# First expert stage: the shared blocks of all four token chunks ahead of the routed ones, in plain fp32

### What is the reference?

```python
probs = softmax(xf @ router_w + router_b)
tw, ti = top_k(probs, 8)                      # of 64 experts
tw = tw / sum(tw)
for e in range(64):                           # routed, H = 32
    h = silu(xf @ W1[e] + B1[e]) @ W2[e] + B2[e]
    acc += sum(where(ti == e, tw, 0))[:, None] * h
shared = sum over 2 experts of silu(xf @ SW1 + SB1) @ SW2 + SB2    # H = 256
x = layernorm(xf + acc + shared)
```

### What was edited?

The 16 shared steps (four chunks, four blocks) form a list of their own, `dense1`, and run ahead of all routed steps. Their products are one plain fp32 matmul each, on the weights and tokens as loaded and with the SiLU's output unsplit; each chunk's sum and the summed shared bias are added to `X` on VectorE (`dense_add`). The 64 routed steps follow, in order of chunks, with three fp32r matmuls per product as before. The logits stand behind the first three shared products; the top 8 are found before the exponential, which then handles the 8 peaks as well; the routing weights are split into halves before they are turned, so that each turned group needs one copy. GpSimd splits all four token chunks and the routed weights only; ScalarE rounds the selection matrix. The bias product takes 128 rows (the weights' halves against the bias twice).

```diff
-    a["m1_b2"] = np.concatenate([x["L0_ffn_b2"], x["L0_ffn_sb2"]])
+    a["m1_b2"] = np.tile(x["L0_ffn_b2"], (2, 1))
+    a["m1_sb2"] = x["L0_ffn_sb2"].T
 ...
-        shared, routed = list(range(KB1, NB1)), list(range(KB1))
 ...
-        steps1 = [(c, kb) for c in (0, 1) for kb in shared] + [(c, kb) for c in (0, 1) for kb in routed]
-        steps1 += [(c, kb) for c in (2, 3) for kb in shared + routed]
 ...
-        w_groups = [KB1] + list(range(0, KB1, 4))
 ...
+        routed = list(range(KB1))
+        dense1 = [(c, kb) for c in range(NCH) for kb in shared]
+        steps1 = [(c, kb) for c in range(NCH) for kb in routed]
+        dense_bank = (3, 4, 7, 3)
 ...
+        w_groups = list(range(0, KB1, 4))
 ...
             sp.wait_ge(y_ready, NG)
+            sp.dma_start(sel1_raw, dram["sel1"].rearrange("p (a b) -> p a b", b=128)).then_inc(sel_in, 16)
             sp.dma_start(m1_w2, dram["m1_w2"].rearrange("p (a b) -> p a b", b=128)).then_inc(late_in, 16)
-            sp.dma_start(sel1_f, dram["sel1"].rearrange("p (a b) -> p a b", b=128)).then_inc(late_in, 16)
 ...
+            def dense_in(n):
+                c, kb = dense1[n]
+                pe.wait_ge(normed, c + 1)
+                if n >= 3:
+                    pe.wait_ge(dense_silu, n - 2)
+                pe.matmul(bank[n % 3][:, :], w1_plain[:, kb], X[:, tok(c)], start=True, stop=True).then_inc(dense_up, 1)
+            def dense_out(n):
+                c, kb = dense1[n]
+                if n == 0:
+                    pe.wait_ge(late_in, 16)
+                if kb == KB1 and c == 2:
+                    pe.wait_ge(normed, NCH)
+                if kb == KB1 and c == 3:
+                    pe.wait_ge(dense_added, 1)
+                pe.wait_ge(dense_silu, n + 1)
+                pe.matmul(bank[dense_bank[c]][:, :], m1_w2[:, kb], hid[n % 3], start=(kb == KB1), stop=(kb == NB1 - 1))\
+                    .then_inc(dense_down, 1)
 ...
             def turn(g):
                 if g == 0:
                     pe.wait_ge(cw_ready, 1)
+                    pe.wait_ge(dense_added, 2)
                 if g >= 2:
                     pe.wait_ge(cwt_split, g - 1)
                 for t in range(4 * g, 4 * g + 4):
-                    ins = pe.transpose(bank[3 + g % 2][:, 128 * (t % 4):128 * (t % 4) + 128],
-                                       cw2[:, t].rearrange("p a e -> p (a e)"), const(K_ID, 128))
+                    ins = pe.transpose(bank[4 + g % 2][:, 128 * (t % 4):128 * (t % 4) + 128],
+                                       cw2[:, t].bitcast(f32).rearrange("p a e -> p (a e)"), const(K_ID, 128))
                 ins.then_inc(cwt_ready, 1)
 ...
                 if n < 3:
-                    pe.wait_ge(soft_in, 1)
-                if n >= 3:
+                    pe.wait_ge(dense_silu, len(dense1) - 2 + n)
+                else:
                     pe.wait_ge(silu_done, n - 2)
 ...
-                product(pe, bank[n % 3][:, :], [w[:, kb] for w in w1_halves], x_halves[c % 2], True, True)\
+                product(pe, bank[(n + 1) % 3][:, :], [w[:, kb] for w in w1_halves], x_halves[c], True, True)\
                     .then_inc(up_ready, 1)
 ...
+                if n == 0:
+                    pe.wait_ge(cwt_split, NCH)
+                    pe.wait_ge(sel_cast, 1)
+                if n == 2:
+                    pe.wait_ge(dense_added, NCH)
+                if n >= 3:
+                    pe.wait_ge(scaled, n - 2)
+                pe.matmul(bank[spread_bank[n % 3]][:, :], sel1[:, kb, :], cw_halves[:, tok(c)],
+                          start=True, stop=True).then_inc(spread_ready, 1)
 ...
-                    pe.matmul(bank[6 + c % 2][:, :], wts["m1_b2"][:, :], cwt[0:E1 + ES, tok(c)],
+                    pe.matmul(bank[6 + c % 2][:, :], wts["m1_b2"][:, :], cw_halves[:, tok(c)].bitcast(f32),
                               start=False, stop=True).then_inc(m1_out, 1)
 ...
             for n in range(3):
-                up(n)
+                dense_in(n)
+            logit(0)
+            logit(1)
+            ND = len(dense1)
+            for n in range(ND):
+                if n + 3 < ND:
+                    dense_in(n + 3)
+                dense_out(n)
+                if n == ND - 4:
+                    turn(0)
+                    turn(1)
+                if n == ND - 3:
+                    turn(2)
+                    turn(3)
+                if n >= ND - 3:
+                    up(n - (ND - 3))
 ...
             weights(0)
             weights(1)
-            chunk(0)
-            chunk(1)
-            for n in range(POOL1):
-                low_half(pool, n)
-            pool.tensor_copy(sel1, sel1_f).then_inc(sel_cast, 1)
-            for g in range(2, len(w_groups)):
-                weights(g)
-            chunk(2)
-            chunk(3)
+            for c in range(NCH):
+                pool.wait_ge(normed, c + 1)
+                halve(pool, x_halves[c][0], x_halves[c][1], X[:, tok(c)], x_split)
+            weights(2)
+            weights(3)
 ...
+        def act_select(act):
+            act.wait_ge(sel_in, 16)
+            act.activation(sel1, sel1_raw, ACT.Copy).then_inc(sel_cast, 1)
         def act_moe1(act):
-            act.wait_ge(soft_in, 2)
-            act.activation(logits, logits, ACT.Exp).then_inc(soft_out, 1)
+            for n, (c, kb) in enumerate(dense1):
+                act.wait_ge(dense_up, n + 1)
+                if n >= 3:
+                    act.wait_ge(dense_down, n - 2)
+                act.activation(hid[n % 3], bank[n % 3][:, :], ACT.Silu, bias=m1_b1[:, kb:kb + 1])\
+                    .then_inc(dense_silu, 1)
+                if n == 3:
+                    act.wait_ge(soft_in, 1)
+                    act.activation(logits_all, logits_all, ACT.Exp).then_inc(soft_out, 1)
 ...
+            def dense_add(c):
+                dve.wait_ge(x_split, c + 1)
+                dve.wait_ge(route_ready, c // 2 + 1)
+                dve.wait_ge(dense_down, KBS * (c + 1))
+                dve.scalar_tensor_tensor(X[:, tok(c)], bank[dense_bank[c]][:, :], sb2_sum[:, :], X[:, tok(c)], ADD, ADD)\
+                    .then_inc(dense_added, 1)
 ...
+                link(dve, dve.tensor_tensor(logits[:, r], logit_of[h], spread(wts["r1_b"][:, :], 1, 8), ADD))
+                for t in range(8 * h, 8 * h + 8):
+                    ins = dve.max(best[:, t], logits[:, t])
+            link(dve, ins)
+            peak = best[:, :, 0]
+            dve.tensor_tensor(logits, logits, spread(peak, 2, E1), SUB)
+            dve.tensor_tensor(top, best, spread(peak, 2, 8), SUB).then_inc(soft_in, 1)
+            dense_add(0)
 ...
             for t in range(NT):
 ...
-            link(dve, ins)
+                ins = dve.match_replace(kept[:, t], top[:, t], logits[:, t], 0.0)
+            link(dve, dve.tensor_reduce(rowv[:, 0], top, AX.X, ADD))
+            dve.reciprocal(rowv[:, 1], rowv[:, 0])
             link(dve, dve.tensor_tensor(kept, logits, kept, SUB))
-            link(dve, dve.tensor_reduce(rowv[:, 1], kept, AX.X, ADD))
-            link(dve, dve.reciprocal(rowv[:, 2], rowv[:, 1]))
-            link(dve, dve.tensor_tensor(cw2[:, :, 0], kept, spread(rowv[:, 2], 2, E1), MUL))
-            dve.tensor_copy(cw2[:, :, 1], cw2[:, :, 0]).then_inc(cw_ready, 1)
+            link(dve, dve.tensor_tensor(kept, kept, spread(rowv[:, 1], 2, E1), MUL))
+            link(dve, dve.tensor_copy(cw2[:, :, 0], kept))
+            dve.tensor_tensor(cw2[:, :, 1], kept, cw2[:, :, 0].bitcast(f32), SUB).then_inc(cw_ready, 1)
+            dense_add(1)
 ...
             for g in range(NCH):
 ...
                 dve.wait_ge(cwt_ready, g + 1)
-                w, o = bank[3 + g % 2], cw_halves[:, tok(g)]
-                dve.tensor_copy(cwt[0:64, tok(g)], w[0:64, :])
-                link(dve, dve.tensor_copy(o, w[:, :]))
 ...
+                dve.tensor_copy(cw_halves[:, tok(g)], bank[4 + g % 2][:, :]).then_inc(cwt_split, 1)
+            dense_add(2)
+            dense_add(3)
```

More of the change, by code:

```diff
@@ L194, in build @@
         w_out = sb("w_out", [128, MH * 128])
+        sb2_sum = sb("sb2_sum", [128, 1])
         ident_b, band_b = (sb(n, [128, 128], bf16) for n in ("ident_b", "band_b"))
@@ L721, in dve_ssm @@
                 dve.tensor_tensor(X[:, tok(c)], X[:, tok(c)], bank[4 + c][:, :], ADD).then_inc(resid_ready, 1)
[L724 to L729, removed]
+        logits_all = place(0, NT * (E1 + 8))
+        logits = logits_all[:, 0:NT * E1].rearrange("p (t e) -> p t e", t=NT)
+        top = logits_all[:, NT * E1:].rearrange("p (t e) -> p t e", t=NT)
+        kept = place(1152, NT, E1)
+        cw2 = place_half(2176, NT, 2, E1)
+        best = place(4224, NT, 8)
+        rowv = place(4352, 2, NT)
         cw_halves = place_half(6400, T)
@@ L735, in build @@
         m1_w2 = place(W0, NB1, 128)
-        sel1_f = place(W0 + 128 * NB1, KB1, 128)
-        W0 += 128 * (NB1 + KB1)
+        w2_low = place_half(W0, NB1, 128)
+        W0 += 128 * NB1
         sel1 = place_half(W0, KB1, 128)
```

(153 more changed lines are left out.)

### What does the profiler show before the change?

The page is one execution under the profiler, slowest core; times in us unless marked ns, Lnnn a source line. Parts: engine busy times, 40 slices in busy tenths (PEclk is TensorE's granted clock), DMA queues, the critical chain, the costliest instruction groups (busy, mean ns, idle before and its releaser), DMA issues.

```text
span 791.5 us, 12075 instructions
## 1 busy us (share of the span) xinstructions
PE 613.3 (77%) x4620; PEld 346.5 (44%) x4620; DVE 508.0 (64%) x972; ACT 414.3 (52%) x576; POOL 135.2 (17%) x142
## 2 busy tenths in 40 slices
PE   3987997767999997785999899835599947049990
PEld 1446783546887784241222222211333315037770
DVE  8999999797887687685351752246914656105675
ACT  4721111454777777447999999832556616013340
POOL 0100000583100003021000000002300000642654
PEclk9998988769999999785999999958899967569995
DMA  5008003000000005026400000000463100262531
GB/s 187 0 6 162 3 5 120 0 1 0 1 2 0 1 2 241 20 80 206 140 1 1 28 27 1 1 27 0 158 188 97 38 27 0 67 201 80 163 111 33
DMA packets 32425, 48.01 MB, mean 61 GB/s; under 512 B 13479, under 2 KB 18537, under 8 KB 31561
## 3 DMA queue, kind: packets, MB, share of 16 engines
q1 hardware_dynamic: 28737, 36.35, 14.7%
q0 software_dynamic: 3632, 10.90, 4.1%
HBM read 34.70 MB, written 10.34 MB: 57 GB/s over the span
## 4 chain that ended last, share of the span: by engine, by line
PE 48%; DVE 29%; issue 7%; ACT 7%; DMA 3%; POOL 3%; SPq 2%; POOLq 0%; ACTq 0%; DVEq 0%
PE banks L1304 7%; PE banks L1285 6%; ACT work L1337 4%; PE banks L237 4%; PE banks L238 4%; PE banks L239 4%; PE banks L1467 4%; DVE work L309 3%; PE banks L1477 3%; PE banks L1281 2%; DVE work L308 2%; PE banks L814 2%; POOL x_sorted L1556 2%; SPq L1086 2%; PE banks L279 2%
## 5 line engine op out<-in xcount | busy, mean ns | idle before, releaser
L1337 ACT ACTIVATE work<-banks 128x1024 f32<-128x1024 f32 (+2 forms) x192 | 173.4, 953 | 36.0 <-PE banks L1285 34.7
L1285 PE MATMUL banks<-half 32*128 32x512 f32 (+2 forms) x384 | 89.2, 488 | 14.7 <-POOL half L1030 6.7
L1304 PE MATMUL banks<-work,arena 128*32 128x512 f32 (+2 forms) x768 | 97.2, 579 | 2.8 <-DVE work L1374 2.3
L1285 PEld LDWEIGHTS banks<-half 32*128 32x128 f32 x384 | 35.6, 186 | 111.0 <-ACT work L1337 83.6
L1374 DVE TENSOR_TENSOR work<-work,cst 128x1024 f32<-128x1024 f32 x32 | 38.2, 1222 | 65.7 <-ACT work L1337 65.7
L891 ACT ACTIVATE arena<-banks,w_m_b 128x512 f32<-128x512 f32 x80 | 55.2, 690 | 43.5 <-PE banks L239 43.4
L237 PE MATMUL banks<-half 128*128 128x512 f32 x160 | 67.1, 420 | 3.5 <-ACT half L895 2.0
L238 PE MATMUL banks<-half 128*128 128x512 f32 x160 | 64.5, 403 | 0.0
L239 PE MATMUL banks<-half 128*128 128x512 f32 x160 | 64.5, 403 | 0.0
L952 DVE TENSOR_TENSOR arena<-arena,banks 128x512 f32<-128x512 f32 x64 | 44.0, 687 | 24.7 <-ACT arena L891 23.7
L1347 DVE COPY arena<-banks 128x512 f32<-128x512 f32 (+2 forms) x40 | 23.3, 584 | 49.1 <-PE banks L1304 49.1
(11 more groups left out here) (270 smaller groups left out, 1188.9 us busy)
## 6 DMA issues: line engine op xcount, KB each, us to landing
half<-q_parts SPq DMA_DIRECT2D x32, 256.0 KB, 3.8
q_parts<-half SPq DMA_DIRECT2D x16, 256.0 KB, 4.2
arena<-arena SPq DMA_DIRECT2D x64, 64.0 KB, 2.1
arena<-in_rope SPq DMA_DIRECT2D x2, 1536.0 KB, 8.0
half<-k_parts SPq DMA_DIRECT2D x16, 128.0 KB, 2.9
x_sorted<-in_empty SPq DMA_DIRECT2D x1, 1950.0 KB, 13.9
arena<-x_sorted SPq DMA_DIRECT2D x15, 130.0 KB, 3.8
w_m_w<-in_m_w SPq DMA_DIRECT2D x1, 1280.0 KB
```

Source lines behind the costliest of these rows:

```text
L1285: ins = pe.matmul(bank[kv][:, 0:4 * w].rearrange("p (h q) -> p h q", h=4), k_rows[n][r, b, k0:k0 + 128], q_rows[r, b, :, q0:q0 + w], start ...
L1304: ins = pe.matmul(bank[4 + o % 2][32 * kv:32 * kv + 32, 0:4 * w], vt[n][:, tile, kv, :], p[:, kv % 2 * CH:kv % 2 * CH + 4 * w], start=(kt ...
L1337: act.activation(p, two[hp][:, :, 0:4 * w], ACT.Exp, scale=HD ** -0.5).then_inc(exp_done, 1)
```

### How long did it take before?

| | |
|---|---|
| median of three runs | 794.84 us |
| profiled execution, its own time | 793.35 us |
| its span in the trace | 791.5 us |
| PE busy | 613.3 us (77%) |
| DVE busy | 508.0 us (64%) |
| ACT busy | 414.3 us (52%) |
| POOL busy | 135.2 us (17%) |
| granted TensorE clock, mean | 0.875 |

### What was expected?

VectorE's routing chain was taken to bound the stage to 184.25 us, then PE to 305.10 us. Terms of -17.2 and +3 us summed to -14 us, giving 781.0 us, between 775.5 and 788.0 us.

### Faster or slower?

Faster: a run takes 1.7% less time than it did.

The changed kernel takes 782.9 us (median of four runs, 781.83 to 783.41) against 795.23 us for the kernel before in the same job: 0.9833 of its time, 95% interval 0.9814 to 0.9852. The profiled execution took 781.83 us, with a span of 780.0 us against 791.5 us.

The account below looks back on a forecast made before the run.

Parts of the forecast that it names:

- a 14 us gain was summed: Whole stage: -17.2 us in the routed stretch plus 3 us for a later start of routed work, -14 us.
- four chunks of routed blocks alone take 103.7 us, so 17.2 us less: Second stretch, filled by PE: 25.92 us per chunk without shared work, 103.7 us for four, against 120.85 us.
- the routed work starts 2 or 3 us later: Seam of the two stretches: routed work starts about when it did, perhaps 2 or 3 us later with the pipeline's filling.
- PE is through at about 185 us and the routing chain near 183: End of first stretch: PE finishes plain products and turning at about 185 us, VectorE's routing chain near 183 us.
- the weights come 3 to 5 us later: Routing chain on VectorE: weights some 3 to 5 us later, then one copy per group instead of three operations.
- The delay that the forecast named: Routing chain before the weights: one more subtraction and the first dense sum stand in it, some 3 to 5 us.
- half clock at first, and logits that end near 155 us for it: Start of the plain products: PE begins at half clock, so the logits end somewhat later, about 155 us.
- The feared other side: Plain products: half clock throughout, 1.8 us per matmul, 26 us more, about 807 us; called unlikely, any slowdown given 0.06.
- the prediction took it as unchanged: Rest of the span: what follows the stage was taken as unchanged.

### Why was the prediction right?

It was: 781.0 us forecast, 782.9 us measured, and a stage 14.0 us shorter where a 14 us gain was summed. The stage is counted here from the first product of the layer norm's mean ahead of it to the last bias product of the routed steps.

**The main cause.** The kernel is faster because the eight shared steps of chunks 2 and 3 left the stretch that PE fills without a gap. From the first spread (the product that brings the routing weights to 128 rows) to the last bias product that stretch took 120.85 us before and takes 108.91 us now, 11.9 of the stage's 14.0 us. Leaving these eight steps out of the kernel before, and changing nothing else, shortened it by 10.97 us (to 109.88), 48 matmul records of about 0.23 us each, and the run by 9.0 us (interval 6.4 to 11.5).

**What made the move free.** The moved work went into a stretch in which VectorE's routing chain ended last and PE was busy for only 19.71 of 32.37 us before (the columns are the stretch, its us, then busy us and instructions of PE, PEld, DVE, ACT and POOL, and the clock):

```profile
151.88:184.25 32.37, 19.71 (x67) 15.13 (x67) 28.52 (x72) 13.37 (x19) 22.59 (x19) 0.71 0.00 1
```

Although PE does 27 plain products there after the logits (two more follow the first spread), the first spread now comes 47.0 us after the norm's first product instead of 49.1. That needed the shorter work on the turned weights, which PE turns in four groups and VectorE then copies: with three VectorE operations per group put back instead of one, the changed kernel lost 6.0 us, over two fifths of the gain. The new order of the top 8 and the exponential was worth nothing that can be measured: with the old order put back as well, the loss was 5.6 us. The stretch is full now: with each plain product cut to 256 of its 512 columns the first spread came after 40.5 instead of 47.0 us, so more work of this size put there would no longer be free. No run moved the shared steps with their split products kept, so what the plain form is worth by itself is not shown.

**The forecast that four chunks of routed blocks alone take 103.7 us, so 17.2 us less.** Counted from the point where the routed steps run without a wait (189.19 us), the rest of the stage takes 102.76 us, 18.1 less than the 120.85 us before. The first routed products lie ahead of that point.

**The forecast that the routed work starts 2 or 3 us later.** By the same count it starts at 53.15 instead of 49.08 us after the norm's first product, 4.1 us later. -18.1 + 4.1 = -14.0 us: both terms are a little larger than forecast, and that their errors cancel is luck. The split also depends on the cut: taken at the first spread in both kernels, the same 14.0 us are 11.9 in the routed stretch and 2.1 ahead of it.

**The forecast that PE is through at about 185 us and the routing chain near 183.** The last plain product ended at 186.19 us, and the last turned group was copied at 182.99 us. The times are right, but for the chain not for the reason given. The prediction had late weights and then the groups; in fact the weights were ready at 172.85 us, VectorE idled 6.45 us, and the groups came when PE, busy with plain products, turned them from 179.49 us on. PE now sets when the routed work starts; the halved products, which brought it 6.5 us forward, show it.

**The forecast that the weights come 3 to 5 us later.** This step failed, without harm. The turning could begin at 172.94 us before; now the weights are ready at 172.85 us, which is 37.8 and 36.8 us after the norm's first product. The delay that the forecast named did come: the exponential ended at 161.53 us, but the first dense sum stands ahead of the next step of the chain and waited for PE until 164.19 us. The two lines (the exponential and the dense sum):

```profile
160.37 1.16 ACT L917 ACTIVATE arena<-arena 128x1152 f32<-128x1152 f32 x1
164.19 0.75 DVE L946 SCALAR_TENSOR_TENSOR X<-banks,sb_sum,X 128x512 f32<-128x512 f32 x1 [4.32 <-PE banks L809]
```

What the forecast put at nothing is what became shorter. The change took a fill of 1.76 us out of the chain, and its sum now runs over 128 columns instead of 1024 (0.27 against 1.22 us). And the forecast allowed no change in the length of VectorE's other operations, which had been long because GpSimd was working beside them. These are VectorE's operations on the weights before (a subtraction, a sum, a multiplication, a copy):

```profile
164.84 2.30 DVE L925 TENSOR_TENSOR arena<-arena 128x1024 f32<-128x1024 f32 x1
167.17 1.22 DVE L926 TENSOR_REDUCE arena<-arena 128x16 f32<-128x1024 f32 x1
...
168.71 1.88 DVE L928 TENSOR_TENSOR arena<-arena 128x1024 f32<-128x1024 f32 x1
170.62 2.26 DVE L929 COPY arena<-arena 128x1024 f32<-128x1024 f32 x1
```

And these are the subtraction, the multiplication, the copy and the added subtraction of the changed kernel:

```profile
168.44 1.16 DVE L966 TENSOR_TENSOR arena<-arena 128x1024 f32<-128x1024 f32 x1
169.64 1.23 DVE L967 TENSOR_TENSOR arena<-arena 128x1024 f32<-128x1024 f32 x1
170.90 0.69 DVE L968 CAST half<-arena 128x1024 fp32r<-128x1024 f32 x1
171.63 1.22 DVE L969 TENSOR_TENSOR half<-arena,half 128x1024 fp32r<-128x1024 f32 x1
```

The same subtraction took 2.30 us and takes 1.16. The stretch around the operations before tells GpSimd's share (the fifth pair of busy time and instructions):

```profile
161.60:172.90 11.30, 6.56 (x24) 4.71 (x22) 11.11 (x37) 6.92 (x11) 11.04 (x8) 0.80 0.00 0
```

And the stretch around those of the changed kernel:

```profile
164.80:172.90 8.10, 8.10 (x21) 3.56 (x20) 7.96 (x40) 2.95 (x6) 0.08 (x1) 1.00 0.00 0
```

GpSimd was busy for 11.04 of 11.30 us before, splitting hidden rows and casting the selection matrix; the change took that work from it, and it is busy for 0.08 of 8.10 us now. With the old operations put back into the changed kernel, where GpSimd had no work beside them, they took 1.22, 1.23 and 0.69 us. The sum over 1024 columns took 1.22 us in both, so not every operation was held up. An earlier subtraction of the same shape in that kernel, in a stretch in which GpSimd was busy for 7.68 of 8.00 us, took 2.13 us:

```profile
156.66 2.13 DVE L956 TENSOR_TENSOR arena<-arena 128x1024 f32<-128x1024 f32 x1
154.00:162.00 8.00, 6.86 (x16) 2.69 (x16) 7.38 (x8) 5.12 (x6) 7.68 (x8) 1.00 0.00 0
```

The Trainium skill, page "SBUF — State Buffer", section "SBUF: two separate sides", says that a VectorE operation with two SBUF inputs and a GpSimd operation that reads SBUF exclude each other on a shared pair of ports; the trace agrees for the subtraction, with 2.30 against 1.16 us.

**The forecast of half clock at first, and logits that end near 155 us for it.** The clock is right in kind and small: the stretch from 154.31 to 159.75 us has a mean clock of 0.69, then 1.00 for 19.74 us. The feared other side, half clock all through the plain products, did not come. The logits ended at 155.41 us, but not for this reason: the last eight took 1.10 us where they had taken 1.98 before. They began later, 18.3 against 16.7 us after the norm's first product, because VectorE delivered the last chunk later (PE waited 1.77 us for it). The kernels that share this code had 17.1 to 18.3 us, so part of it differs from one execution to another.

**A term that the prediction lacked.** PE now goes from the plain products into the routed steps without a long wait (at most 0.65 us), and the clock stays at 1.00. Before, PE stood waiting for the groups, and its first nine matmuls of the routed stretch took 3.91 us at a mean clock of 0.56, where nine of 0.227 us take 2.04: about 1.9 us lost.

```profile
184.25:188.16 3.91, 3.91 (x10) 3.12 (x11) 0.69 (x2) 0.73 (x2) 0.79 (x1) 0.56 0.00 0
```

Two kernels show what such a start costs: the changed kernel with three operations per group had a clock of 0.58 over the first 3.6 us, and its routed stretch took 110.51 us; with five matmuls that nothing uses added in PE's waits it was 1.00 and 108.89 us. The Trainium skill, page "TensorE: Matmul & The Clock Gate", section "What's actually happening", gives 1.2 GHz for an array that has been idle and 2.4 GHz for a busy one; the rows agree on the two levels, with stretches at 0.50 and at 1.00.

**Stage against whole.** The profiled spans differ by 11.5 us, 2.5 less than the stage, since the rest of the span was 624.1 us after and 621.6 before; the prediction took it as unchanged. Seven profiles of kernels that hardly differ there had 621.6 to 627.5 us, so the change is not needed to explain it; that none of it comes from the change is not shown. One share is seen: the first projections of the attention took 10.48 us at clock 0.78 before and 11.51 us at 0.70 after.

### What carries over to other kernels?

Find the stretch in which the bounding engine has no gap, and the stretch next to it where another engine's chain ends last; independent work moved from the first to the second pays by its time in the first, as far as the second has room, even if it takes more of the engine's time there (here 2 plain products of 0.86 us instead of 6 split matmuls of 0.23). Then look at the few serial operations at the seam, for they are exposed on both sides: once as a wait, and a second time as a lower clock behind it (here 0.58 and 1.6 us). Take the length of an operation from a row only after looking at what its neighbour engines did beside it.

### What did the runs show of the hardware that was not expected?

VectorE's subtraction on 128x1024 floats took 2.30 us beside a busy GpSimd and 1.16 us beside an idle one; a copy of that size took 2.26 and 0.69 us; a sum over them took 1.22 us either way. A PE that was busy for 3.74 of 8.65 us ran its next 3.63 us at a mean clock of 0.58, and one that was busy for 7.76 of 8.66 us stayed at 1.00. Nearly identical code around the stage took 621.6 to 627.5 us in seven executions.
